# Attention scores exponentiated two heads at a time in a ring of two pairs of PSUM banks, late maxima with one pair of banks

### What is the reference?

```python
q, k, v = split(xn @ W_q.T), split(xn @ W_k.T), split(xn @ W_v.T)
attn = softmax(scale * einsum('bnqd,bnkd->bnqk', q, k), axis=-1)
o = einsum('bnqk,bnkd->bnqd', attn, v)
x = x + a_alpha * (merge(o) @ W_o.T)
...
x = x + f_alpha * swiglu(ada_rmsnorm(x))
```

### What does the change do?

A score turn now covers two heads: two matmuls into a pair of banks, one exponential over both (1,024 columns). The ring has two such pairs (banks 6 and 7, 0 and 1) in place of three single banks. The late maxima have the pair 2 and 3 alone, where they had 0 to 3; their 16 turns are spread over steps 0 to 8 as `LATE` says, and each waits for the reduction of the one before. Products use bank 4; everything turned in the stage uses bank 5. The maxima rows of the third and fourth group are turned at the end of steps 6 and 10 (4 and 8 before), and the next batch's norm begins after step 9 (8 before). Other hunks follow from the banks: what the next batch's norm turns, and which semaphore stands for a free bank. Cut to its core:

```diff
@@ -43,10 +43,11 @@
 R_ALPHA_A, R_ALPHA_F, R_ALPHA_F_B, R_L3 = range(4)
 NR = 4
 
-RING = (4, 5, 6)
-
-RING_ORDER = [turn for s in range(STEPS) for turn in
-              [("score", 4 * s + j) for j in range(G)] + ([("rows", 1 + s // 4)] if s in (4, 8) else [])]
+
+RING = (6, 0)
+MAXIMA, PRODUCTS, MISC = 2, 4, 5
+
+LATE = (2, 2, 1, 2, 1, 2, 2, 2, 2)
 
 SEMAPHORES = (
 
@@ -95,24 +96,23 @@
 
 def attention_step(E, b, s):
     E.score(b, s, 0)
+    done, now = sum(LATE[:s]), sum(LATE[:s + 1])
+    if now > done:
+        E.late_maxima(b, done)
     E.score(b, s, 1)
-    if s < HEADS - LEAD:
-        E.late_maxima(b, s, 0)
-    E.score(b, s, 2)
-    if s >= 5 and s % G == 1:
-        E.group_norm(b, s // G - 1, 2 if s < 10 else 0)
+    if s in (5, 9, 13):
+        E.group_norm(b, s // G - 1)
     if s:
         E.products(b, s - 1)
         if s % G == 0:
             E.group_out(b, s // G - 1)
-    E.score(b, s, 3)
-    if s in (4, 8):
-        E.rows(b, 1 + s // G, None)
-    if s < HEADS - LEAD:
-        E.late_maxima(b, s, 1)
-        if s % G == G - 1:
-            for part in range(4):
-                E.parts(b, 2 + s // G, part)
+    if now > done + 1:
+        E.late_maxima(b, done + 1)
+    if now > done and now in (8, 16):
+        for part in range(4):
+            E.parts(b, 1 + now // 8, part)
+    if s in (6, 10):
+        E.rows(b, 2 + s // 10, MISC)
 
...
@@ -184,14 +184,13 @@
 def one_batch(E, b):
     n, more = b + 1, b + 1 < B
     E.loads(b)
-    for s in range(LEAD):
+    for s in range(9):
         attention_step(E, b, s)
     nn = norm_next(E, n) if more else iter(())
-    for s in range(LEAD, LEAD + 6):
+    for s in range(9, 15):
         attention_step(E, b, s)
         next(nn, None)
-    for s in range(LEAD + 6, STEPS):
-        attention_step(E, b, s)
+    attention_step(E, b, 15)
     if more:
         E.qk_product(n, 0, 0, 2)
...
@@ -764,36 +768,30 @@
                     e.wait_ge(S["d_lead"], first + m - 1)
                 self.mm(psum[:, bank, :], QS[0:STACK, h, t * P:(t + 1) * P], KS[0:STACK, h, :], True, True).then_inc(S["pe_lead"], 1)
 
-            def late_maxima(self, b, s, half):
-                e, h = self.e, LEAD + s
-                done = 16 * b + 2 * s + half
+            def late_maxima(self, b, k):
+                e, (h, half) = self.e, divmod(k, 2)
                 e.wait_ge(S["stack1"], 16 * 12 * (b + 1))
-                if s:
-                    e.wait_ge(S["d_late"], done - 1)
-                    if s == 5 and half:
-                        e.wait_ge(S["d_on"], 4 * b + 1)
+                if k:
+                    e.wait_ge(S["d_late"], 16 * b + k)
                 elif b == 0:
                     e.wait_ge(S["d_lead"], LEAD * TT)
-                    e.wait_ge(S["a_rows"], 2)
                     e.wait_ge(S["d_mean"], 2)
                 else:
                     e.wait_ge(S["d_hv"], 8 * b)
-                for k in range(2):
-                    t = 2 * half + k
-                    ins = self.mm(psum[:, t, :], QS[0:STACK, h, t * P:(t + 1) * P], KS[0:STACK, h, :], True, True)
+                for i in range(2):
+                    t = 2 * half + i
+                    ins = self.mm(psum[:, MAXIMA + i, :], QS[0:STACK, LEAD + h, t * P:(t + 1) * P], KS[0:STACK, LEAD + h, :], True, True)
                 ins.then_inc(S["pe_late"], 1)
 
             def rows(self, b, g, bank):
                 e = self.e
                 e.wait_ge(S["d_parts"], 16 * b + 4 * g + 4)
-                if bank is None:
...
+                else:
+                    reach(e, S["d_hv"], 8 * b - 1)
+                for i in range(2):
+                    ins = self.mm(psum[:, RING[j] + i, :], KS[0:STACK + 3, h + i, kc * P:(kc + 1) * P], QS[0:STACK + 3, h + i, :],
+                                  True, True)
+                ins.then_inc(S["pe_score"], 1)
 
             def products(self, b, s):
                 e, (g, kc) = self.e, divmod(s, G)
-                e.wait_ge(S["a_exp"], 64 * b + 4 * s + 4)
+                e.wait_ge(S["a_exp"], 2 * STEPS * b + 2 * s + 2)
                 if s == 0:
                     e.wait_ge(S["a_v"], 2 * b + 2)
-                    e.wait_ge(S["d_lead"], LEAD * TT * (b + 1))
+                    reach(e, S["a_qt16"], 4 * b)
+                    if b == 0:
+                        e.wait_ge(S["d_lead"], LEAD * TT)
                 elif kc == 0 and g == 1:
                     e.wait_ge(S["a_oa"], b + 1)
                 elif kc == 0:
                     e.wait_ge(S["d_oa"], 3 * b + g - 1)
                 for j in range(G):
-                    ins = self.mm(psum[32 * j:32 * j + 32, 7, :], VA[:, kc, G * g + j, :], PR[:, s % 2, j, :], kc == 0, kc == TT - 1,
-                                  tile_position=(0, 32 * j))
+                    ins = self.mm(psum[32 * j:32 * j + 32, PRODUCTS, :], VA[:, kc, G * g + j, :], PR[:, s % 2, j, :],
+                                  kc == 0, kc == TT - 1, tile_position=(0, 32 * j))
                 ins.then_inc(S["pe_av"], 1)
 
-            def group_norm(self, b, g, bank):
+            def group_norm(self, b, g):
                 e = self.e
                 if g == 0:
                     e.wait_ge(S["a_oa"], b + 1)
-                    e.wait_ge(S["d_late"], 16 * b + 10)
+                    reach(e, S["d_fin"], 4 * b)
                 else:
                     e.wait_ge(S["d_oa"], 3 * b + g)
-                if g == 1:
-                    e.wait_ge(S["d_late"], 16 * b + 16)
-                if g == 2 and b + 1 < B:
-                    e.wait_ge(S["d_ev_a"], 4 * (b + 1) + 2)
+                    e.wait_ge(S["a_rows"], 4 * b + min(g + 2, 4))
+                if g == 3:
+                    e.wait_ge(S["d_on"], 4 * b + g)
                 for t in range(TT):
-                    ins = self.turn(psum[:, bank, t * P:(t + 1) * P], OA[:, g % 2, t * P:(t + 1) * P], ident[:, :])
+                    ins = self.turn(psum[:, MISC, t * P:(t + 1) * P], OA[:, g % 2, t * P:(t + 1) * P], ident[:, :])
                 ins.then_inc(S["pe_oat"], 1)
 
             def turn_on(self, b, c):
                 self.e.wait_ge(S["d_on"], 4 * b + 4)
-                if c == 1 and b + 1 == B:
-                    self.e.wait_ge(S["d_late"], 16 * B)
...
+                e.wait_ge(S["pe_score"], 2 * STEPS * b + 2 * s + j + 1)
                 if s >= 2:
                     e.wait_ge(S["pe_av"], STEPS * b + s - 1)
-                e.activation(PR[:, s % 2, j, :], psum[:, bank, :], ACT.Exp, scale=SOFTMAX_SCALE).then_inc(S["a_exp"], 1)
+                e.activation(PR[:, s % 2, 2 * j:2 * j + 2, :], psum[:, RING[j]:RING[j] + 2, :], ACT.Exp, scale=SOFTMAX_SCALE
+                             ).then_inc(S["a_exp"], 1)
 
             def group_out(self, b, g):
                 if g == 0:
                     self.e.wait_ge(S["pe_av"], STEPS * b + 4)
-                    self.e.activation(OA[:, 0, :], psum[:, 7, :], ACT.Copy).then_inc(S["a_oa"], 1)
+                    self.e.activation(OA[:, 0, :], psum[:, PRODUCTS, :], ACT.Copy).then_inc(S["a_oa"], 1)
 
             def turn_on(self, b, c):
...
@@ -1292,10 +1282,10 @@
                 e.tensor_reduce(NM[:, h // G, t:t + 1, h % G], psum[:, bank:bank + 1, :], AX.X, ALU.max,
                                 negate=True).then_inc(S["d_lead"], 1)
 
-            def late_maxima(self, b, s, half):
-                e, h, t = self.e, LEAD + s, 2 * half
-                e.wait_ge(S["pe_late"], 16 * b + 2 * s + half + 1)
-                e.tensor_reduce(NM[:, h // G, t:t + 2, h % G], psum[:, t:t + 2, :], AX.X, ALU.max,
+            def late_maxima(self, b, k):
+                e, h, t = self.e, LEAD + k // 2, 2 * (k % 2)
+                e.wait_ge(S["pe_late"], 16 * b + k + 1)
+                e.tensor_reduce(NM[:, h // G, t:t + 2, h % G], psum[:, MAXIMA:MAXIMA + 2, :], AX.X, ALU.max,
                                 negate=True).then_inc(S["d_late"], 1)
```

More of the change, by code:

```diff
@@ L201, in one_batch @@
         E.qk_product(n, 0, 1, 3)
-    E.group_norm(b, NG - 1, 6)
+    E.group_norm(b, NG - 1)
     for c in range(KC):
@@ L475, in whole_half, with turned @@
             return XN[:, 2 * th:2 * th + 2, :].rearrange("p t d -> p (t d)").rearrange("p (c n) -> p c n", c=KC)
+        def turned(kind, th, c):
+            return (MAXIMA + th, 2 * P * c) if kind == "a" else (2 * th + c, 0)
         def flat(w):
@@ L696, in norm_turned @@
                     elif th == 0:
-                        e.wait_ge(S["d_late"], 16 * (b - 1) + 15)
-                    else:
-                        e.wait_ge(S["d_on"], 4 * (b - 1) + 2)
+                        e.wait_ge(S["d_late"], 16 * b)
                 else:
@@ L706, in norm_turned @@
                 for c in range(KC):
+                    bank, at = turned(kind, th, c)
                     for t2 in range(2):
                         t = 2 * th + t2
-                        ins = self.turn(psum[:, 2 * th + c, t2 * P:(t2 + 1) * P], XN[:, t, c * P:(c + 1) * P], ident[:, :])
```

(41 more changed lines are left out.)

### What did one profiled run look like?

How to read it: one execution, slowest core, us unless ns; L and a number is a source line. 1 busy time by engine, 2 the same in 40 slices (tenths; PEclk the granted TensorE clock), 3 DMA queues, 4 the chain that set the end, 5 groups by cost and what they waited for, 6 DMA issues and landing times.

```text
span 1427.7 us, 18697 instructions
## 1 busy us (share of the span) xinstructions
PE 1172.6 (82%) x6538; PEld 736.9 (52%) x6538; DVE 938.5 (66%) x1823; ACT 678.6 (48%) x1129; POOL 150.7 (11%) x169
## 2 busy tenths in 40 slices
PE   5369898989898988989898989898898889885532
PEld 4124765267635763476436763576347652664431
DVE  5685675757675776567575767577657754444877
ACT  1346245743575346723574357534672367334220
POOL 1600100010001000010001000100001000101445
PEclk9679998999989998999899999999899989997775
DMA  3930333041312142043304132214103320012411
GB/s 80 274 94 5 80 78 86 11 84 34 69 71 49 35 100 73 1 83 72 90 13 83 35 68 72 60 25 101 73 11 73 79 80 2 17 34 93 134 56 59
DMA packets 73580, 94.23 MB, mean 66 GB/s; under 512 B 8424, under 2 KB 64392, under 8 KB 73232
## 3 DMA queue, kind: packets, MB, share of 16 engines
q1 hardware_dynamic: 71728, 85.69, 24.6%
q0 software_dynamic: 1760, 7.34, 1.7%
HBM read 69.51 MB, written 23.10 MB: 65 GB/s over the span
## 4 chain that ended last, share of the span: by engine, by line
PE 55%; DVE 25%; ACT 11%; issue 6%; DMA 2%; POOL 1%; SPq 0%; POOLq 0%; DVEq 0%; ACTq 0%
PE psum L913 9%; PE psum L851 9%; PE psum L837 8%; PE psum L946 6%; PE psum L783 4%; PE psum L918 4%; DVE NM L1292 3%; PE psum L765 3%; PE psum L962 2%; PE psum L709 2%; DVE HV L1400 2%; ACT HV L1135 2%; ACT PR L1095 2%; ACT Q L1143 2%; PE psum L726 2%
## 5 line engine op out<-in xcount | busy, mean ns | idle before, releaser
L1095 ACT ACTIVATE PR<-psum 128x512 f32<-128x512 f32 x512 | 274.2, 597 | 101.6 <-PE psum L837 99.0
L1292 DVE TENSOR_REDUCE NM<-psum 128x1 f32<-128x512 f32 x256 | 169.3, 683 | 44.4 <-PE psum L765 44.4
L837 PE MATMUL psum<-QS,KS 99*128 99x512 bf16 x512 | 177.6, 407 | 17.3 <-ACT PR L1095 10.6
L1298 DVE TENSOR_REDUCE NM<-psum 128x2 f32<-128x1024 f32 x128 | 152.9, 1222 | 51.8 <-PE psum L783 51.3
L837 PEld LDWEIGHTS psum<-QS,KS 99*128 99x128 bf16 x512 | 48.4, 101 | 189.7 <-ACT PR L1095 137.5
L851 PE MATMUL psum<-PR,VA 128*32 128x512 f32 x1024 | 139.3, 617 | 0.7 <-ACT PR L1095 0.7
L765 PE MATMUL psum<-KS,QS 96*128 96x512 bf16 x256 | 99.6, 408 | 39.9 <-DMA KS<-qk_parts 16.7
L639 POOL TENSOR_SCALAR rms<-ss 128x2 f32<-128x2 f32 x48 | 12.8, 267 | 1130.6 <-DVE ss L1203 1130.0
L1117 ACT ACTIVATE SG<-psum 128x512 f32<-128x512 f32 x64 | 38.2, 597 | 168.1 <-PE psum L918 168.1
L962 PE MATMUL psum<-WUP_high,Hh 128*128 128x512 f32 x256 | 110.1, 430 | 0.1
L962 PE MATMUL psum<-WUP_low,Hh 128*128 128x512 f32 x256 | 103.4, 404 | 0.0
(11 more groups left out here) (199 smaller groups left out, 2541.6 us busy)
## 6 DMA issues: line engine op xcount, KB each, us to landing
HW<-in_hyper SPq DMA_DIRECT2D x32, 512.0 KB, 3.9
qk_parts<-QT SPq DMA_DIRECT2D x32, 384.0 KB, 4.7
QS<-qk_parts SPq DMA_DIRECT2D x96, 128.0 KB, 4.1
KS<-qk_parts SPq DMA_DIRECT2D x96, 128.0 KB, 4.1
XA<-in_x SPq DMA_DIRECT2D x8, 512.0 KB, 4.9
X<-in_x SPq DMA_DIRECT2D x8, 512.0 KB, 3.9
mid<-X SPq DMA_DIRECT2D x8, 512.0 KB, 2.6
x<-mid SPq DMA_DIRECT2D x8, 512.0 KB, 4.8
```

The lines of the kernel that those rows point to most:

```text
L837: self.mm(psum[:, RING[at % 3], :], KS[0:STACK + 3, h, kc * P:(kc + 1) * P], QS[0:STACK + 3, h, :], True, True).then_inc(S["pe_score"], 1)
L1095: e.activation(PR[:, s % 2, j, :], psum[:, bank, :], ACT.Exp, scale=SOFTMAX_SCALE).then_inc(S["a_exp"], 1)
L1292: e.tensor_reduce(NM[:, h // G, t:t + 1, h % G], psum[:, bank:bank + 1, :], AX.X, ALU.max, negate=True).then_inc(S["d_lead"], 1)
L1298: e.tensor_reduce(NM[:, h // G, t:t + 2, h % G], psum[:, t:t + 2, :], AX.X, ALU.max, negate=True).then_inc(S["d_late"], 1)
```

### How long did it take before?

| | before |
|---|---|
| median of 3 executions | 1437.13 us (1432.46 to 1439.36) |
| profiled execution: its time / its span | 1429.62 us / 1427.7 us |
| PE (TensorE matmul) busy | 1172.6 us, 82% |
| DVE (VectorE) busy | 938.5 us, 66% |
| ACT (ScalarE) busy | 678.6 us, 48% |
| mean granted TensorE clock | 0.915 |
| exponentials, line 1095 | 512 instructions, 597 ns each, 274.2 us |
| score matmuls, line 837 | 512 instructions, 407 ns each |
| late maxima matmuls, line 783 | 256 instructions, 422 ns each |
| late maxima reductions, line 1298 | 128 instructions, 1222 ns each, 152.9 us |

### What was expected?

TensorE, busy for most of the attention stage, was taken as the bound, with everything behind the stage waiting for it. 5.5 - 1.5 = 4 us a batch, 32 us in eight: 1437 + 32 = 1469 us, range 1446 to 1492 us.

### What happened to the run time?

Run time went up by 2.4%.

The kernel now takes 1471.95 us, median of 4 executions (1465.40 to 1475.89); the kernel before took 1436.51 us (1432.46 to 1439.36). The ratio is 1.0244, 95% interval 1.0195 to 1.0293: slower by 35.4 us.

The account below looks back on a forecast made before the run.

Parts of the forecast that it names:

- The turn and what waits behind it: Late maxima, steps 0 to 8: one bank pair makes 2.05 us turns, TensorE's in-order scores wait too; 5.5 us longer a batch.
- 1.5 us more for other work and the slow clock: Steps 0 to 8: a group's turning, its copy and the slow starting clock lift 32.8 us of turns to 34.3 us.
- The gain in the last seven steps: Last seven steps: two-head exponentials end ScalarE's 0.33 us waits, about 2 us, less 0.5 us for maxima rows; 1.5 us gained.
- the term for the rows: Last seven steps: the last group's maxima rows leave one step before they are needed, taking some 0.5 us back.
- The other side: Attention: 1.9 us turns partly covered, steps 0 to 8 grow 1.5 us, last seven shrink 2.6 us; 1428 us; faster: 0.06.

### Why was the prediction right, and where its steps missed?

**The main cause.** The late maxima lost one of their two pairs of PSUM banks, and their 16 turns in a batch became serial: matmuls, 1.23 us of reduction, matmuls again, 2.00 us from one reduction to the next. With nothing but that put into the kernel before, it went from 1435.73 to 1494.11 us; with the reductions of the changed kernel cut from 1.23 to 0.29 us, it went from 1471.95 to 1423.52 us, a part of it by a higher granted clock at the start of the stage (0.94 in place of 0.76); with the exponentials of the changed kernel cut back to one head each, it stayed at 1476.72 us. TensorE's idle time ahead of these matmuls rose from 0.1 to 44.1 us. The forecast was 1469 us, the time 1471.95 us.

**The turn and what waits behind it: right, with some luck in the sum.** The prediction put a turn at 2.05 us (measured 2.00 us: 0.63, 1.23 and 0.14 us where it had 0.64, 1.23 and about 0.2, which add up to 2.07), said that the scores behind a waiting matmul wait too, and made the first nine steps of a batch (0 to 8) 5.5 us longer; the mean of eight batches rose by 5.49 us, from 28.76 to 34.25 us. The mechanism is the one that the runs show, but so close a hit is luck in part. It counted 16 turns of one length and 1.5 us more for other work and the slow clock, which it did not take apart. Measured, only nine to twelve of the 15 distances from reduction to reduction in a batch are a turn of 2.00 to 2.07 us; the others are longer, by TensorE's own work or by a low clock, so that the mean is 2.20 us. And the granted clock at the stage's start was a little lower than before (0.76 in place of 0.80 over the first 14 us); in batches of a like clock the nine steps grew by 4.7 to 5.1 us. The Trainium skill, PSUM — Partial Sum Buffer, says under "Engine vs sequencer instructions" that matmuls start and complete in program order; the traces agree, with 0.98 us of idle TensorE while scores of the next pair stood behind the waiting matmuls. The Trainium skill, PSUM — Partial Sum Buffer, "PSUM bank collisions raise a hardware error", says that two engines must not be in the same bank and 32-partition quadrant at once; no run here shows it. In this kernel the next matmuls would also overwrite scores that are still to be reduced.

**The gain in the last seven steps: right in sign, too large, and put down to the wrong part.** The prediction counted 1.5 us a batch: 2 us from exponentials over two heads without the wait between steps, less 0.5 us for the last group's maxima rows, which now leave one step before their use. Measured: 0.99 us (18.14 to 17.15 us; 1.22 us in the first seven batches, and 0.57 us lost in the last, at a granted clock of 0.91 in place of 1.00). The 0.33 us that most steps waited went from inside each two steps, but 0.71 us stand ahead of the last two. And the last seven steps gain as much with single exponentials on the same four banks, 16.84 us: the fourth score bank and the order of the work earn it, the wide instruction nothing. And the term for the rows was too small: ahead of the step that needs them TensorE does nothing for 0.80 us or more in every batch, and ScalarE stands still for 1.85 to 1.87 us, of which a part is the wait that other steps have too. The transfer of the rows ends about 0.4 us before TensorE starts again in all eight batches; a kernel that sends them earlier was not run. The Trainium skill, Perfetto Trace Analysis, "Optimizing Scalar/DVE Operations", says that larger operations can improve throughput if the engine is saturated; the runs agree from the other side: ScalarE was busy for 48% of the span before, and between the changed kernel with single exponentials and with double ones its busy time falls by 13 us (671.7 to 658.6 us), while the executions of the two overlap (1471.60 to 1479.90 us and 1465.40 to 1475.89 us).

**A term that the prediction left out.** From the last exponential of one batch to the first of the next the profiled execution takes 1.21 us longer (107.41 to 108.63 us). Of this 0.53 us lie directly behind the last exponential, where TensorE has more left to do (5.83 instead of 5.30 us until the group's output is turned), and about 0.4 us ahead of the first, which waits for two scores now; the rest is a lower clock in some batches. The prediction had nothing for this. With it the account closes: 8 times 5.49 us, less 8 times 0.99 us, plus 7 times 1.21 us, plus a start that is 1.0 us later, less an end that is 0.2 us shorter, makes 45.3 us, the difference of the spans of the two profiled executions. That is 5.7 us a batch where the sum had 4: the missed gain and the missed term make up the rest. The medians differ by 35.4 us only, so that the forecast of 32 us owes some of its closeness to luck.

**The other side.** The prediction saw a faster kernel if turns of 1.9 us were covered by other work. Only the turn inside a step is covered: TensorE has 1.97 us of work there. Across two steps it has one pair of scores, and that gap stays open.

### What carries over to other kernels?

Before banks are moved from one ring to another, work out the turn of the ring that loses them: producer, hand-over, consumer, hand-over. With one buffer that turn is a lower bound for every use, and on an engine that takes instructions in order it holds back all that stands behind it. An engine that is waited for need not be busy: here VectorE had 41% of its time free in the stretch that it set. And wider instructions on an engine that is not full need not buy anything: here they bought nothing clear of the noise. Look whether the extra buffer that came with them did the work.

### What did the runs show of the hardware?

- A ScalarE exponential over 1,024 PSUM columns costs 0.975 us in a row of four, two over 512 columns 1.007 us in a row of eight. So merging two saves 0.03 us where they follow one another without a break.
- The hand-overs across PSUM are small beside the work: of the 2.00 us turn, 1.23 us are reduction and 0.59 us the two matmuls (their ends are modelled by the profile); 0.04 us pass from their end to the reduction and 0.14 us from its end to the next matmuls.
- TensorE's clock at the start of the stage differs between batches of one execution: a maxima matmul pair took 1.06 us where the granted clock was at 1.2 GHz and 0.59 us at 2.4 GHz, and with it a turn 2.42 or 2.00 us. The stretch between ScalarE's second and third table load of a batch took 41.6 or 43.1 us, the longer one in 2 of 7 batches before and in 3 of 7 after. In a longer one of after TensorE had been idle for 1.93 us, then ran matmuls of 0.63 us each for 3 us in place of 0.40 us (granted clock 0.74 over 5 us, of which TensorE was busy for 3.08 us); in a shorter one of before it was idle for the same 1.93 us and busy for 3.07 of the same 5 us, at a clock of 1.00. What decides it stays open.
